# A two-phase transformer block: steps 10 and 11, dummy rows and row tables moved in the overlap of its phases

### What is the reference?

```python
h = layernorm(x) * (1 + ca) + sa                  # x: (16, 256, 128); ca, sa, ... from silu(c) @ wmod
x = x + ga * attention(h)                         # 16 heads of 8, rope, causal, softmax
h = layernorm(x) * (1 + cb) + sb
xn = rmsnorm(h) * ln_w
vals, idx = top_k(xn @ Wg + bg, 2)                # 8 experts, 2 of them for each token
out = sum over e of w_e * ((silu(xn @ W1a_e + b1a_e) * (xn @ W1b_e + b1b_e)) @ W2_e + b2_e)
x = x + gb * out
```

### What was edited?

Ranks and placing are done at step 11 instead of 10 in the drain, `first_tiles` at step 0 instead of 3, `last_tiles` one step sooner, the first four loads of rows ahead of the transfer of `mod_b`, and the dummy rows ahead of the loads of tiles 13 and 14 and of `gb_sb`. The loads of rows are divided otherwise among the drain's iterations, in the same order.

```diff
@@ SyncE, iteration
+                if i == B - 1:
+                    sp.wait_ge(early_table.sem, len(early_table.names))
+                    sp.wait_ge(sent[0], 64 * ((EARLY_B + 1) // 2))
+                    sp.wait_ge(sent[1], 64 * (EARLY_B // 2))
+                    for n in range(4):
+                        load(tile_number(n))
                 if s2:
                     if due(pool3b.after(i - 2, "shifted")):
                         sp.wait_ge(pool3b.sem, pool3b.after(i - 2, "shifted"))
                     sp.dma_start(mod_b[:, i % 2, :], mod_rows[i:i + 1, :].broadcast_to([P, 4 * D])).then_inc(mod_in[i % 2], 16)
                 if s1:
                     place_max(i + 1, 1)
-                if i == B - 1:
-                    sp.wait_ge(early_table.sem, len(early_table.names))
-                    sp.wait_ge(sent[0], 64 * ((EARLY_B + 1) // 2))
-                    sp.wait_ge(sent[1], 64 * (EARLY_B // 2))
-                    for n in range(4):
-                        load(tile_number(n))
+                if i == B + 3:
+                    sp.wait_ge(last_table.sem, last_table.after(0, "ends"))
+                    pad_experts()
                 if i >= B:
-                    n = 3 * (i - B) + 3
-                    for n in range(max(n, 4), n + 3):
+                    n = 3 * (i - B) + 4
+                    for n in range(n, min(n + 3, EARLY)):
                         load(tile_number(n))
@@ SyncE, after the pipeline
             sp.wait_ge(probs_used, B * 2 * HG)
             sp.dma_start(gb_sb, mod_rows[:, 3 * D:].unsqueeze(0).broadcast_to([P, B, D])).then_inc(gb_in, 16)
-            sp.wait_ge(last_table.sem, last_table.after(0, "ends"))
-            pad_experts()
             sp.wait_ge(padded, 16 * E)
@@ VectorE, iteration
-                        if k == 10:
+                        if k == (10 if i < B else 11):
                             place(bs)
                     if sending and k < 3:
                         place_rows(i - 4, k)
-                    if i == B - 1 and k == 3:
+                    if i == B - 1 and k == 0:
                         first_tiles()
+                    if i == B + 2 and k == NK - 1:
+                        last_tiles(0)
                     if i == B + 3:
-                        last_tiles(k)
+                        last_tiles(k + 1)
@@ TensorE, iteration
-                    if placing and k == 10:
+                    if placing and k == (10 if i < B else 11):
                         pe.wait_ge(logits_ready, bs + 1)
                         ranks(bs)
```

### What does the profiler show before the change?

How to read it: one execution, slowest core, us unless ns; L and a number is a source line. 1 busy time by engine, 2 the same in 40 slices (tenths; PEclk the granted TensorE clock), 3 DMA queues, 4 the chain that set the end, 5 groups by cost and what they waited for, 6 DMA issues and landing times.

```text
span 551.0 us, 20072 instructions
## 1 busy us (share of the span) xinstructions
PE 450.4 (82%) x6425; PEld 327.7 (59%) x6426; DVE 438.3 (80%) x1397; ACT 369.2 (67%) x913; POOL 329.2 (60%) x472
## 2 busy tenths in 40 slices
PE   4688999988889888988889787987599999999300
PEld 2445566655556555655555676976487878888300
DVE  4478888999999999998998488778467777777467
ACT  2346778777676776777765667767578888988400
POOL 3433356577777778777765458866334544555554
PEclk9999999998999999998997789889889999999955
DMA  8411011122022211222001301224621111111086
GB/s 222 123 29 42 23 41 51 56 65 67 11 70 71 66 50 28 70 70 65 31 25 51 84 26 56 61 70 96 157 60 49 53 55 49 51 53 38 14 263 195
DMA packets 44891, 37.95 MB, mean 69 GB/s; under 512 B 9235, under 2 KB 37478, under 8 KB 44801
## 3 DMA queue, kind: packets, MB, share of 16 engines
q1 hardware_dynamic: 35328, 25.59, 18.1%
q0 software_dynamic: 4544, 8.54, 4.4%
q10 hardware_dynamic: 4928, 2.67, 1.6%
HBM read 24.77 MB, written 12.78 MB: 68 GB/s over the span
## 4 chain that ended last, share of the span: by engine, by line
DVE 36%; PE 21%; issue 14%; ACT 10%; DMA 7%; SPq 6%; POOL 3%; DVEq 1%; ACTq 1%; POOLq 0%
DVE nmax L848 8%; DVE qk_tok L1142 4%; DVE xhat L816 3%; PE bank L1247 3%; ACT silu_a L755 3%; DVE hl L1129 3%; ACT qk_t L721 2%; DVE send L930 2%; PE bank L1254 2%; DMA out_dram<-we_lo 2%; PE bank L1289 2%; POOL expert_outs L607 2%; PE bank L1267 2%; ACT qk_tok L745 2%; DVE turn_s L832 2%
## 5 line engine op out<-in xcount | busy, mean ns | idle before, releaser
L848 DVE TENSOR_REDUCE nmax<-bank 128x2 f16<-128x384 f32 (+1 forms) x192 | 114.8, 600 | 20.9 <-PE bank L1254 19.0
L662 ACT ACTIVATE probs<-bank 128x512 f32<-128x512 f32 (+1 forms) x192 | 100.4, 524 | 42.1 <-PE bank L1279 41.3
L607 POOL DMA_INDIRECT expert_outs<-qk_tok,number_of x78 | 79.0, 1012 | 75.9 <-ACT qk_tok L745 56.8
L1142 DVE SCALAR_TENSOR_TENSOR qk_tok<-bank,b_sb,silu_a 128x256 f32<-128x256 f32 x156 | 72.5, 480 | 50.9 <-ACT silu_a L755 49.6
L1247 PE MATMUL bank<-qk_t 24*64 24x64 f16 (+3 forms) x1024 | 74.5, 246 | 27.7 <-DVE nmax L848 18.4
L1442 PE MATMUL bank<-xt,we_hi 128*128 128x256 f16 x312 | 87.0, 279 | 3.4 <-DVE qk_tok L1142 2.3
L1444 PE MATMUL bank<-xt,we_lo 128*128 128x256 f16 x312 | 86.9, 279 | 0.0
L1443 PE MATMUL bank<-xt,we_hi 128*128 128x256 f16 x312 | 86.7, 278 | 0.0
L736 ACT ACTIVATE hh<-qk_tok 128x256 f16<-128x256 f32 x156 | 64.4, 413 | 26.5 <-DVE qk_tok L1142 25.3
L510 POOL DMA_INDIRECT expert_rows<-send,pos_i x64 | 64.9, 1013 | 27.1 <-DVE tok L935 15.2
L755 ACT ACTIVATE silu_a<-bank,b_sb 128x256 f32<-128x256 f32 x156 | 69.1, 465 | 13.7 <-PE bank L1444 12.7
(11 more groups left out here) (165 smaller groups left out, 1087.7 us busy)
## 6 DMA issues: line engine op xcount, KB each, us to landing
g_in<-expert_rows SPq DMA_DIRECT2D x39, 132.0 KB
qk_t<-nmax_t SPq DMA_DIRECT2D x256, 0.5 KB
mod_b<-mod_rows SPq DMA_DIRECT2D x16, 256.0 KB
we_lo<-expert_outs SPq DMA_DIRECT2D x16, 256.0 KB, 3.5
wstage<-in_L_ffn_W1a_dram SPq DMA_DIRECT2D x16, 128.0 KB
wstage<-in_L_ffn_W1b_dram SPq DMA_DIRECT2D x16, 128.0 KB
wstage<-in_L_ffn_W_dram SPq DMA_DIRECT2D x16, 128.0 KB
out_dram<-we_lo ACTq DMA_DIRECT2D x16, 128.0 KB, 3.8
```

The costliest lines, as they stand in the source:

```text
L607: pool.indirect_dma_start(out=outs, out_offset=bass.IndirectOffsetOnAxis(ap=number_of[:, r, s:s + 1], axis=0), in_=y_sb[:, r, s, :], in_of ...
L662: nc.scalar.activation(probs[:, k // 3, first:end], col_bank[k % 2][:, 0:end - first], ACT.Exp, scale=SM_SCALE).then_inc(probs_ready, 1)
L848: nc.vector.tensor_reduce(nmax[:, pair, js[0]:js[-1] + 1, 3 * DK + c], scores, AX.X, ALU.max, negate=True).then_inc(max_ready, 1)
L1142: nc.vector.scalar_tensor_tensor(out=h32[:, f], in0=banks[f][:, TS:2 * TS], scalar=b1_sb[:, 1, bass.ds(e * FB + f, 1)], in1=silu_a[:, f], ...
```

### What were the times without the change?

| | |
|---|---|
| median of 3 runs | 554.0 us (552.98 to 554.93) |
| the profiled execution | 553.08 us, its span 551.0 us |
| PE busy | 450.4 us, 82% |
| DVE busy | 438.3 us, 80% |
| ACT busy | 369.2 us, 67% |
| POOL busy | 329.2 us, 60% |
| granted clock of PE, mean | 0.94 |

### What happened to the run time?

Run time went down by 1.3%.

The changed kernel takes 547.65 us at the median (544.66 to 548.12, 4 runs), the kernel before beside it 554.37 (552.98 to 554.93): a ratio of 0.9871, 95% interval 0.9831 to 0.9912. Run once more beside the last experiments it had 0.9864 (0.9812 to 0.9916). So it is faster by 1.3%, some 7 us. The profiled execution took 547.95 us, its span is 545.9.

The account below looks back on a forecast made before the run. The drain was taken as bound by a queue of transfers at its end, by DVE and by POOL. Terms -7.2 (A), -3.2 (B), +1.5 (C) gave -8.9 from 553.08, 544.2, stated as 544.5 us; range 539.5 to 550.5.

Parts of the forecast that it names:

- Part A: End of drain: dummy rows before `gb_sb` remove the 7.6 us stall at tile 15 except 0.4; gain 7.2 us.
- the 0.4 us put for a rest of the wait: Tile 15's rows: stall still allowed for, since they would land only 0.5 us before PE wants them.
- queue: Rival, chance 0.17: tile 15's rows still come late behind `gb_sb`; Part A gives 1.6 to 3, some 549.5 us.
- Part B: Drain iterations 16 to 18: ranks and placing at step 11 fill PE's wait for `member`; gain 3.2 us.
- Iteration 18: ... nothing of POOL stands behind them; 2.0: DVE waits of 0.74 and 1.19 us go in iteration 18, bringing the gain from 1.2 to 3.2 us.
- The 0.4 us of iteration 16: What remains of DVE's 1.07 us gain there, limited by its wait for POOL's residual at 335.61.
- The lower bound, 1.2: Smallest gain for ranks at step 11, if POOL's lateness eats the third place as it did the first two.
- the clock was to be at 1.00 through iterations 16 to 18: Sign for ranks at step 11, with no PE idle time over 1 us before L1307.
- Part C: Iteration 15: first table at step 0 delays `gated`, PE stops 3.3 us, the clock falls; 1.5 us lost.
- a fall at 296.85: Iteration 15: granted clock goes to 0.50 then; remaining 2.45 us of full-clock PE work takes some 1.7 times as long.
- Circle: Rival, chance 0.04: PE reaches step 11's ranks late, DVE stands at `place`, PE waits in turn; 558.4 us.
- it doesn't do what it says: Rival, chance 0.04: tile 15's loads wait for sends or table, and the start loses the ranks' gain; 553, no change.

Follow-up runs that it names:

- a_alone: Kernel before with only the dummy rows ahead of `gb_sb` and the loads of tiles 13 and 14, last table a step sooner; 546.3 us, ratio 0.986.
- gb_twice: Changed kernel with a second 1 MB transfer behind `gb_sb`, ahead of the loads of tile 15 and later; 553.7 us, 0.997 of before.
- second profile: The changed kernel run again, unedited, beside the experiments; 547.3 us, 0.986 of before.
- best_step10: Changed kernel with first table at step 1, POOL's residual before a scatter, third scatter behind sends, ranks and placing at step 10; 547.5 us, 0.989 of before.
- c_alone: Kernel before with only the first table at step 0 and the first four loads ahead of `mod_b`; 553.0 us, ratio 0.999.

### Why was the prediction right, and where it was off?

The forecast was 544.5 with 539.5 to 550.5; measured 547.65, and 8.0 us gained in the part at issue where 8.9 had been summed.

- **Part A, -7.2 predicted, -7.2 measured** (tile 14 to 38: 119.2 to 112.0 in `a_alone`). Its price came from the pace of the tiles, taken to a tile behind the stall, which takes in the half-clock matmuls there; this is the step that made the forecast. That it hits to 0.1 us is in part luck. The stall was worth 7.3 and not 7.6, since the step from tile 15 to 16 takes 4.94 us and not 4.65 also where nothing stalls, and the 0.4 us put for a rest of the wait, with a margin of 0.5 us in the same sum, didn't arise. The margin was some 1.5 us: PE came only 1.0 us sooner and not 3.2, `gb_sb` 1.0 and not 1.9, and it took 9.8 us and not 9.2. The rival "queue" was real as a mechanism (`gb_twice`) and did not strike.
- **Part B, -3.2 predicted, -0.8 to -1.2 measured.** The step that failed is "Iteration 18: ... nothing of POOL stands behind them; 2.0". Up to `xn` of that iteration the total was nearly right, 1.2 predicted and 1.0 measured (2.2 in the second profile). What stands behind it is the send buffer: ACT at step 3 waits until the rows of sequence 13 are sent (1.7 us, 2.5 in the second profile), a wait that had no idle time in the trace of before and so was not in its list. The 0.4 us of iteration 16 did not reach the residual either, for the scatter of 2.0 us. The lower bound, 1.2, was given for just this case, POOL's lateness eating the third gain too. `best_step10` shows that the 3 us are in the edit and were held back by POOL. One sign did not come: the clock was to be at 1.00 through iterations 16 to 18, and it was 0.85 from 340 to 350 us and 0.83 from 360 to 370.
- **Part C, +1.5 predicted, +0.1 measured** at tile 0 (-0.3 at the end in `c_alone`). The mechanism is as told: PE waits at step 3 for `gated`, and the clock falls and stays. The mis-sized terms are two. The table takes 3.6 us in its new place and not 4.6, so PE's wait was 1.9 us and not 3.3; and the lower clock cost PE 1.0 us up to the first rows, where 1.7 were summed (from a fall at 296.85; the trace of before has it at 296.7, worth 0.1). The 17.2 us of two other profiles, 1.4 more, show that such a cost can occur when the clock falls earlier.
- "Circle" and "it doesn't do what it says" left no trace: DVE never waits for ranks in the drain's step 11. (Its one wait for them, 2.1 us, is in iteration 15.)
- The time is 3.2 us above the forecast. Of this 0.9 us are the sum's; 0.6 were lost in the forecast itself, as 544.2 and the 0.9 by which the median is higher make 545.1 and not 544.5; 0.4 are the kernel before, whose median in four runs is 554.4 and not 554.0. The rest, 1.3 us, is within the spread of the changed kernel's executions, 544 to 549 us, part of which arises ahead of the mark, in a stretch the change does not touch.

### What carries over to other kernels?

Price a stall by the pace of the work on both sides, not by the length of the wait, since what follows at a low clock belongs to it. Where the waiting engine is freed, look for the next wait among those that the trace does not list because they had slack: every semaphore that the freed engine passes, with the time its producer reaches it (here POOL, whose work in order held DVE and ACT up by 1.7 to 3.4 us). And if a freed stall brings little, run the edit again with the follower's order mended before it is thrown away: step 11 was worth 1 us alone and 3 us with POOL's scatters moved.

### What did the runs show of the hardware?

- The 1 MB transfer on SP's queue held POOL's scatters up too, which use another queue. POOL's wait for a scatter to land ended at 388.46 before, at 390.86 after and at 392.70 in `gb_twice`; `gb_sb` had landed at 388.2, 390.5 and 392.3. From 382.2 to 388 us of the changed kernel's trace, packets moved on this queue alone (packets, MB, share), though POOL had issued scatters at 382.92 and 384.20:

```profile
q1 hardware_dynamic: 1465, 0.75, 96.0%
```

- It is not so that everything on SP's queue goes first. In `gb_twice` POOL's queue moved 91 packets from 393 to 400 us while the second transfer was under way, and POOL's wait for the scatters issued at 384.26 and 385.54 ended at 397.06, 3 us before that transfer landed. The prediction had weighed what the Trainium skill states of an engine that goes round between queues packet by packet (DMA: Bandwidth & Descriptors, section Queues, rings and completion order) against one row; for the first transfer the traces of the changed kernel and of `gb_twice` now stand with the row.
- In iteration 15 of the changed kernel PE was busy without a gap from 296.7 us to 307.9 and the granted clock was 0.50 from 298.7 to 312.4. Narrow matmuls without a gap did not bring it back, as in the trace of before. The Trainium skill (TensorE: Matmul & The Clock Gate, Part 1) has the clock return once the engine is kept busy, which would lead one to expect otherwise.
- The same 16 small DVE instructions of the table took 4.6 us at step 3 and 3.6 at step 0. The difference is in the scan (0.73 and 0.17 us) and the first comparison (0.77 and 0.30), the same in the three profiles with step 3 and in the six with step 0. POOL was issuing an indirect transfer during the scan in either place; only the long comparison ran beside a POOL operation on data (0.6 us of it). So POOL's work may explain the comparison and hardly the scan; neither was tried.
